# Five supers of keys made ready ahead of two long attentions, with gains from token-free bounds

### Which function is being tuned?

```python
q = (einsum("bld,ed->ble", x, Wq) + bq).reshape(b, l, 16, 8)
k, v = context @ Wk + bk, context @ Wv + bv        # 6272 rows, 16 heads of 8
att = softmax(einsum("blhd,bmhd->blmh", q, k) / sqrt(8), axis=2)
x = x + einsum("blmh,bmhd->blhd", att, v).reshape(b, l, 128) @ Wo + bo
```

### What was edited?

Ten of the 14 key halves of both later long attentions are projected, split and stacked in the two stages ahead of each of them, between the instructions of those stages. Each K unit is one half: a projection on TensorE, a copy on ScalarE, a subtraction on VectorE. The stacking DMAs go out in two batches of 13. Three supers of values (level 1) and four (level 3) are still projected ahead, and the rest stay in the lead-in, where ScalarE copies them out. The gains no longer look at the queries: `LongGains` takes a bound of the keys and a bound of the queries from the weights alone, rounds them to powers of two, and folds the key gain into the weight `Wk`. For level 1 it runs in the first attention, for level 3 in the rope attention and the quantised feed-forward part. The expert stage behind the first of the two stages waits for the stacking DMAs, since the staged parts lie in `ring`.

```diff
-EARLY1 = [4, 2, 4, 2, 0]
-EARLY3 = [2, 1, 1, 0, 4, 0, 2, 2, 2]
+EARLY_SUPERS = 5
+EARLY_STACKS = [(0, 3), (3, 5)]
+EARLY_UNITS = {1: "KKK" "K" "VKVVK" "VKV" "KK" "KV", 3: "K" "K" "K" "KK" "K" "K" "K" "K" "K" "VVV" "V" "V" "VV" "V"}
 MAX_SUPERS = [3, 2, 2]
...
+class LongGains:
...
+    def dve_rows(self, dve):
+
+        v, step, keys = self.mem.nc.vector, self.mem.dve_step, self.keys[0:CTX + 1, :]
+        dve.wait_ge(self.mem.loaded[self.pack], 16)
+        step(v.tensor_scalar(keys.bitcast(I32), self.w("Wk").bitcast(I32), MAGNITUDE_BITS, None, ALU.bitwise_and))
+        v.tensor_scalar(keys, keys, self.mem.ctx_top[:, SUPERS:SUPERS + 1], None, ALU.mult).then_inc(self.rows_set, 1)
+        v.scalar_tensor_tensor(out=self.squares, in0=self.w("Wq"), scalar=C + 0.5, in1=self.w("Wq"),
+                               op0=ALU.mult, op1=ALU.mult).then_inc(self.rows_set, 1)
+        v.tensor_scalar(self.biases, self.mem.w("consts", "ident"), self.w("bq"), self.w("bq"), ALU.mult, ALU.mult)\
+            .then_inc(self.rows_set, 1)
...
+    def pe_bounds(self, pe, bank):
+        nc, ones, ps = self.mem.nc, self.mem.ones, self.mem.psum
+        pe.wait_ge(self.rows_set, 3)
+        nc.tensor.matmul(ps[:, bank, 0:C], ones[0:CTX + 1, :], self.keys[0:CTX + 1, :], start=True, stop=True)
+        nc.tensor.matmul(ps[:, bank, C:2 * C], ones[:, :], self.squares, start=True, stop=False)
+        nc.tensor.matmul(ps[:, bank, C:2 * C], ones[:, :], self.biases, start=False, stop=True)\
+            .then_inc(self.bounds_ready, 1)
+
...
+    def dve_powers(self, dve, bank):
+
+        v, step, ps = self.mem.nc.vector, self.mem.dve_step, self.mem.psum
+        dve.wait_ge(self.bounds_ready, 1)
+        v.tensor_scalar(self.squares, ps[:, bank, C:2 * C], 1e-30, None, ALU.max)
+        step(v.tensor_scalar(self.biases, ps[:, bank, 0:C], 1e-30, None, ALU.max))
+        bits, roots = self.biases.bitcast(I32), self.squares.bitcast(I32)
+        v.tensor_scalar(bits, bits, EXPONENT_BITS, None, ALU.bitwise_and).then_inc(self.powers_ready, 1)
+        step(v.tensor_scalar(roots, roots, 1, EXPONENT_BITS, ALU.logical_shift_right, ALU.bitwise_and))
+        dve.wait_ge(self.powers_ready, 1)
+
+    def dve_keys(self, dve):
+        v, step, keys = self.mem.nc.vector, self.mem.dve_step, self.w("Wk")
+        step(v.reciprocal(self.keys, self.biases))
+        v.scalar_tensor_tensor(out=keys, in0=self.keys[0:CTX + 1, :], scalar=2.0 ** 13, in1=keys,
+                               op0=ALU.mult, op1=ALU.mult).then_inc(self.keys_scaled, 1)
...
+    def dve_gain(self, dve):
+
+        v, step = self.mem.nc.vector, self.mem.dve_step
+        step(v.scalar_tensor_tensor(out=self.squares, in0=self.squares, scalar=2.0 ** 64, in1=self.biases,
+                                    op0=ALU.mult, op1=ALU.mult))
+        step(v.tensor_reduce(self.top, self.squares, AX_X, ALU.max))
+        step(v.tensor_scalar(self.power, self.top, 2 * SCALE * 2.0 ** -13, 1e-30, ALU.mult, ALU.max))
+        bits = self.power.bitcast(I32)
+        step(v.tensor_scalar(bits, bits, EXPONENT_BITS, None, ALU.bitwise_and))
+        v.tensor_scalar(self.exp_gain, self.power, 2.0 ** -7, None, ALU.mult).then_inc(self.gain_ready, 1)
+        v.reciprocal(self.inverse, self.power).then_inc(self.gain_ready, 1)
+        dve.wait_ge(self.gain_ready, 2)
...
+    def pe_column(self, pe, bank):
+
+        pe.wait_ge(self.powers_ready, 1)
+        self.mem.nc.tensor.matmul(self.mem.psum[:, bank, 511:512], self.biases[0:1, :], self.mem.ones[0:1, 0:1],
+                                  start=True, stop=True).then_inc(self.column_ready, 1)
+
+    def dve_column(self, dve, bank):
+        dve.wait_ge(self.column_ready, 1)
+        dve.wait_ge(self.gain_ready, 2)
+        self.mem.dve_step(self.mem.nc.vector.tensor_scalar(
+            self.q_scale, self.mem.psum[:, bank, 511:512], self.inverse, SCALE * 2.0 ** (7 - 13), ALU.mult, ALU.mult))
+
...
+class EarlyUnits:
...
+    def project(self, pe, i):
+        mem, nc, n = self.mem, self.mem.nc, self.numbers[i]
+        if i == 0:
+            pe.wait_ge(mem.ones_row, 2)
+            pe.wait_ge(self.gains.keys_scaled, 1)
+        j = i - len(self.banks)
+        if j >= 0:
+            pe.wait_ge(self.lows if self.kinds[j] == "K" else self.copied, self.numbers[j] + 1)
+        if self.kinds[i] == "K":
+            last = nc.tensor.matmul(self.bank(i)[:, 0:HALF], mem.w(self.pack, "Wk"),
+                                    mem.ctx_t[0:CTX + 1, n * HALF:(n + 1) * HALF], start=True, stop=True)
+        else:
+            for at, t in enumerate(self.tiles(n)):
+                last = nc.tensor.matmul(self.bank(i)[:, at * C:(at + 1) * C], mem.ctx_t[0:CTX + 1, t * 128:(t + 1) * 128],
+                                        mem.w(self.pack, "Wv"), start=True, stop=True)
+        last.then_inc(self.projected, 1)
 
     def pe(self, pe, count):
-        for unit in range(self.units_projected, self.units_projected + count):
...
+        copy = self.mem.nc.scalar.activation
+        for i in range(self.by_act, self.by_act + count):
+            n = self.numbers[i]
+            act.wait_ge(self.projected, i + 1)
+            if self.kinds[i] == "K":
+                copy(self.part(n, 0), self.bank(i)[:, 0:HALF], ACT.Identity).then_inc(self.highs, 1)
...
+    def dve(self, dve, count):
+        of_keys = [i for i, kind in enumerate(self.kinds) if kind == "K"]
+        for n in range(self.by_dve, self.by_dve + count):
+            dve.wait_ge(self.highs, n + 1)
+            self.mem.nc.vector.tensor_tensor(self.part(n, 1), self.bank(of_keys[n])[:, 0:HALF], self.part(n, 0),
+                                             ALU.subtract).then_inc(self.lows, 1)
+        self.by_dve += count
+
+    def stack(self, sp, b):
+        lo, hi = EARLY_STACKS[b]
+        stack = stack_of(self.mem)
+        sp.wait_ge(self.lows, 2 * hi)
+        for g in range(G):
+            for block_row, part in enumerate([0, 1, 0]):
+                sp.dma_start(stack[32 * block_row:32 * block_row + 32, lo:hi, g, :],
+                             self.parts[32 * g:32 * g + 32, lo:hi, part, :]).then_inc(self.stacked[b], 16)
+        sp.dma_start(stack[96:98, lo:hi, :, :], self.mem.dram["bias_rows"][:, lo:hi, :, :]).then_inc(self.stacked[b], 16)
+
...
+                load_pack(mem, sp, "l1x")
...
+                    if t == 44:
+                        gains.pe_bounds(pe, 1)
+
+                gains.pe_column(pe, Y_BANK)
...
+                gains.dve_rows(dve)
+                gains.dve_powers(dve, 1)
+                gains.dve_keys(dve)
+                gains.dve_gain(dve)
...
+                gains.dve_column(dve, Y_BANK)
...
                 pe.wait_ge(mem.value_ones, 2 if level == 3 else 1)
-                pe.wait_ge(mem.loaded[pack], 16)
-                more = iter(afterwards)
-
-                def project_more(n):
-                    for kind, n in islice(more, n):
-                        project(kind, n)
-
-                for kind, n in at_once:
-                    project(kind, n)
-                pe.wait_ge(*dve_done.at("keys_abs"))
-                nc.tensor.matmul(ps[:, 0, 320:321], keys_abs[:, :], mem.ctx_top[:, SUPERS:SUPERS + 1],
-                                 start=True, stop=True).then_inc(*pe_done.mark("key_bound"))
-                pe.wait_ge(*dve_done.at("key_gain"))
+                for n in late_keys[0:2]:
+                    project("K", n)
                 pe.wait_ge(*dve_done.at("xn"))
                 nc.tensor.transpose(ps[0:C, 0, 0:T], mem.xn[:, :], ident[0:T, 0:T]).then_inc(*pe_done.mark("xnT"))
-                project_more(1)
+                project("K", late_keys[2])
                 pe.wait_ge(*dve_done.at("xnT"))
                 nc.tensor.matmul(ps[0:C, 0, 256:320], mem.w(pack, "Wq"), xnT[:, :], start=True, stop=True)\
                     .then_inc(*pe_done.mark("QT"))
-                project_more(1)
-                pe.wait_ge(*dve_done.at("q_top"))
-                nc.tensor.transpose(ps[0:1, 0, 128:256], q_top[:, :], ident).then_inc(*pe_done.mark("q_topT"))
-                project_more(2)
-                pe.wait_ge(*dve_done.at("q_top1"))
-                nc.tensor.matmul(ps[:, 0, 321:322], mem.ones[0:1, :], q_top1[:, :], start=True, stop=True)\
-                    .then_inc(*pe_done.mark("q_top_all"))
-                for kind, n in more:
-                    project(kind, n)
+                for n in late_keys[3:]:
+                    project("K", n)
+                for n in late_values:
+                    project("V", n)
+                pe.wait_ge(*act_done.at("Q_stack"))
                 pe.wait_ge(*dve_done.at("Q_stack"))
-                pe.wait_ge(low_ready, HALVES)
-                if ready < SUPERS:
-                    pe.wait_ge(values_copied, SUPERS - ready)
+                pe.wait_ge(low_ready, len(late_keys))
+                pe.wait_ge(values_copied, len(late_values))
 
...
+                act.wait_ge(*dve_done.at("Q_parts"))
```

(139 more changed lines are left out.)

190 lines of the change are left out of this document (96 added, 94 removed).

### What did one profiled run look like?

How to read it: one execution, slowest core, us unless ns; L and a number is a source line. 1 busy time by engine, 2 the same in 40 slices (tenths; PEclk the granted TensorE clock), 3 DMA queues, 4 the chain that set the end, 5 groups by cost and what they waited for, 6 DMA issues and landing times. The chain is left out here.

```text
span 716.4 us, 12006 instructions
## 1 busy us (share of the span) xinstructions
PE 526.8 (74%) x4773; PEld 328.5 (46%) x4773; DVE 438.0 (61%) x842; ACT 300.3 (42%) x360; POOL 131.6 (18%) x197
## 2 busy tenths in 40 slices
PE   8799967778689998338800882925686878999947
PEld 5456646754245555213400371824573324555536
DVE  7542225456767775444999999464454666777143
ACT  2588852222657766111700730201131373776711
POOL 2201110000000000205598998001000000000000
PEclk9799985795999999556955895955586578999959
DMA  8333380005620000001000030003000566000000
GB/s 213 68 81 70 73 340 14 0 1 115 147 96 2 2 2 2 3 0 46 0 0 0 1 134 0 2 0 118 0 1 0 118 147 276 2 2 2 2 1 3
DMA packets 17158, 37.34 MB, mean 52 GB/s; under 512 B 5679, under 2 KB 15072, under 8 KB 16388
## 3 DMA queue, kind: packets, MB, share of 16 engines
q1 hardware_dynamic: 17040, 36.46, 17.6%
q0 software_dynamic: 64, 0.11, 0.1%
HBM read 21.90 MB, written 0.03 MB: 31 GB/s over the span
## 5 line engine op out<-in xcount | busy, mean ns | idle before, releaser
L246 POOL TENSOR_TENSOR rstd<-rstd,minus_half 64x1 f32<-64x1 f32 x20 | 11.7, 586 | 469.5 <-DVE rstd L254 469.5
L1259 ACT ACTIVATE ring<-psum,l3x_exp_gain 128x1024 f32<-128x1024 f32 x49 | 54.3, 1113 | 26.6 <-PE psum L1167 26.5
L1259 ACT ACTIVATE ring<-psum,l1x_exp_gain 128x1024 f32<-128x1024 f32 x49 | 54.3, 1113 | 24.2 <-PE psum L1167 24.2
L1181 PE MATMUL psum<-ring,values 128*32 128x128 f32 x1568 | 62.7, 279 | 0.4 <-ACT ring L1259 0.4
L711 ACT ACTIVATE ring<-psum,l0x_key_scale 128x1024 f32<-128x1024 f32 x49 | 52.2, 1113 | 8.2 <-PE psum L607 7.9
L1181 PEld LDWEIGHTS psum<-ring,values 128*32 128x32 f32 x1568 | 37.0, 109 | 24.8 <-issue 19.6
L1415 DVE TENSOR_REDUCE l3x_tops<-psum 128x1 f32<-128x448 f32 x64 | 36.3, 618 | 9.4 <-PE psum L1156 9.4
L1415 DVE TENSOR_REDUCE l1x_tops<-psum 128x1 f32<-128x448 f32 x64 | 36.3, 618 | 9.4 <-PE psum L1156 9.4
L2951 DVE MAX8 l2x_best<-values 128x8 f32<-128x6272 f32 x6 | 40.1, 6691 | 0.1
L2959 DVE MATCH_REPLACE8 values<-l2x_best,values 128x6272 f32<-128x6272 f32 x6 | 40.1, 6676 | 0.0
L2809 PE MATMUL psum<-ring,l2x_refuse 128*128 128x512 bf16 (+1 forms) x13 | 5.2, 402 | 40.5 <-ACT ring L2892 40.5
(11 more groups left out here) (766 smaller groups left out, 1089.4 us busy)
## 6 DMA issues: line engine op xcount, KB each, us to landing
wide<-experts SPq DMA_DIRECT2D x72, 112.0 KB
wide<-experts SPq DMA_DIRECT2D x106, 56.0 KB, 2.0
experts<-in_experts SPq DMA_DIRECT2D x1, 4608.0 KB, 13.5
experts<-in_experts SPq DMA_DIRECT2D x1, 4096.0 KB, 14.9
ring<-in_ctx_tiles SPq DMA_DIRECT2D x1, 2352.0 KB, 9.2
experts<-in_experts SPq DMA_DIRECT2D x1, 2048.0 KB, 7.8
ctx_t<-in_ctx_t SPq DMA_DIRECT2D x3, 672.0 KB, 7.5
w_l0a<-in_l2x SPq DMA_DIRECT2D x1, 1079.5 KB, 5.0
```

What stands on the lines that cost most here:

```text
L1181: last = nc.tensor.matmul(ps[32 * quarter:32 * quarter + 32, O_BANK, 128 * half:128 * half + 128], mem.values[:, at:at + 32], probs[:, t % ...
L1259: nc.scalar.activation(probs[:, t % PROBS, :].rearrange("p (b n) -> p b n", b=2), ps[:, pair:pair + 2, :], ACT.Exp, scale=exp_gain[:, :]). ...
```

### How long did it take before?

| what | value |
|---|---|
| median of three runs | 722.91 us (722.7 to 726.71) |
| the profiled execution's own time | 718.33 us |
| span of the profile | 716.4 us |
| TensorE busy | 526.8 us (74%) |
| VectorE busy | 438.0 us (61%) |
| ScalarE busy | 300.3 us (42%) |
| mean granted TensorE clock | 0.805 |

### Did it help?

Run time went down by 3.6%.

The changed kernel takes 696.28 us (median of four, 695.31 to 702.97) where the kernel before takes 723.18 us (median of four, 722.7 to 726.71). The ratio is 0.9638, with a 95% interval from 0.957 to 0.9705: 26.9 us or 3.6% faster. Ratios in this text leave out disturbed executions, so a ratio need not be the quotient of the medians beside it.

The account below looks back on a forecast made before the run. The lead-ins before the first scores of long attentions 1 and 3 were taken to lie on the path that sets the end; 26 us off, less 9 and 3 us, gives 14 us, or 709 us, 8 in 10 between 699 and 719.

Parts of the forecast that it names:

- The direction and the mechanism: Long attentions 1 and 3: no score starts before the key halves are out; faster by over 1%, chance 0.78.
- 26 us off the lead-ins: Lead-ins of levels 1 and 3, 28.0 and 30.4 us, fall to some 16 us each: 12 + 14 us off.
- 9 us for the moved work in the stages ahead: Stages ahead: twenty subtractions mostly fit VectorE's waits; 20 halves replace 12 value units before token-chain transposes and products: 9 us.
- 3 us for the gains: Chains that compute the gains: 3 us added.
- the price of the values left in the lead-in of level 1: Level 1 lead-in: four supers of values instead of one, about 11 us of projections on TensorE.
- The lead-in of level 1 was put at 16 us: Level 1 lead-in: about 5 + 11 us of projections, with a last copy some 16 us, from 28.0 us.
- the price of a super of values: Lead-ins, TensorE: one super of values takes 2.75 us.
- The lead-in of level 3, forecast at 16 us: Level 3 lead-in: about 6 + 8 us of projections, with a last copy some 16 us, from 30.4 us.
- The feared way to the other side: Stages ahead: VectorE waits at each early subtraction, all twenty cost over 1.6 us, lead-in values run slow; about 726 us.

### Why was the prediction wrong in size?

The main cause of the measured gain is that the lead-ins of the two long attentions, the stretches in front of their first scores, became 31 us shorter in sum: from 28.4 to 29.8 us down to 12.5 to 12.6 us in level 1, and from 30.6 us down to 16.0 to 16.1 us in level 3. Two things did that, and they overlap: ten of the 14 key halves left each lead-in, and the gains no longer wait for the queries.

Moving the keys is nearly enough by itself. With the keys moved and the chain for the query gain put back, the kernel took 701.63 us beside 722.69 us of the kernel before and had lead-ins of 16.0 and 16.7 us: some 20 of the 26.9 us. Dropping that chain then brings only 2 to 5 us more (701.63 us against one time of 699.3 us in the same series and the median of 696.28 us). The other way round the share is less certain. With the gains from the weights alone and all keys left in the lead-ins, the kernel had lead-ins of 21.5 and 22.5 us and took 713.49 us beside 725.31 us of the kernel before and 696.77 us of the changed one: 11.8 us without moving a key. In another series its two short times were 705.3 us, 17 us under the kernel before and 6 us over the changed one. Some 6 us of that difference lie in the clock of the transformer experts: they took 42.4 us at a granted clock of 0.62 in a profile of the first of these two series, and 36.7 us at 0.80 in the kernel before, with the same work for TensorE. So the keys add 6 to 17 us to the gains; and since the kernel with the gains alone also has the query copies back in front of the low parts on VectorE, a part of that may be the order of the copies, which was not tried alone.

The direction and the mechanism were right: the lead-in is on the path, and taking keys out of it ends it earlier. The sizes of several terms were wrong. The forecast was 26 us off the lead-ins, less 9 us for the moved work in the stages ahead, less 3 us for the gains: 14 us. The profiles show 31, 3 and 6 us, or 22 us; the rest of their 24.5 us lies in the top-k attention (1.2 us) and behind the lead-ins. Two steps failed so that the time came out too long: the 9 us for the moved work, and the price of the values left in the lead-in of level 1. The price of the gains failed the other way. Point by point:

- **The lead-in of level 1 was put at 16 us and became 12.6.** The step that failed is the price of a super of values (896 keys), 2.75 us, taken from a single row of the profile of before, in a stretch with a granted clock of 0.61 (176.5 to 179.3 us). Four supers took 6.41 us, 1.60 us each, in a lead-in with the full clock (1.00) all the way, where it had been 0.70 before. That is 4.6 us of the 11 us forecast for them. The lead-in of level 3, forecast at 16 us, is 16.0 us (30.6 before), at a clock of 0.68. That match is part luck: its three supers took 6.20 us for the 8 us forecast, and its four halves 7.0 us for 6 us.
- **The moved work was to cost 9 us in the stages ahead and cost 3.** This was the largest error. The local attention paid 4.4 us and the experts of block 0 paid 2.6 us. But `stage_rwkv`, into which ten key halves and six units of values were put, became 3.6 us shorter in the mean of the profiles. Before, values were projected in large groups right in front of a transpose of the token chain, and the chain stood behind them. The rows of the kernel before: the tokens are ready on VectorE, and the transpose follows 2.9 us and 3.4 us later (110.77 + 0.34 to 114.00, and 124.61 + 0.34 to 128.36).

```profile
110.77 0.34 DVE L266 TENSOR_SCALAR l0a_a<-xn,moments,rstd 64x128 f32<-64x128 f32 x1 [0.66 <-POOL rstd L246]
...
114.00 0.27 PE L1517 MATMUL psum<-w_consts,l0a_a 64*128 64x64 f32 x1
...
124.61 0.34 DVE L266 TENSOR_SCALAR l0a_c<-l0a_x,moments,rstd 64x128 f32<-64x128 f32 x1 [0.66 <-POOL rstd L246]
...
128.36 0.27 PE L1530 MATMUL psum<-w_consts,l0a_c 64*128 64x64 f32 x1
```

The timeline of the changed kernel has the first group of three halves, an early subtraction, and the same two pairs; the waits are 1.4 and 0.6 us.

```profile
113.27 4.82 PE L417 MATMUL psum<-ctx_t,w_l1x 97*128 97x448 f32 x6 [3.52 <-PEq L613]
115.71 0.62 DVE L448 TENSOR_TENSOR ring<-psum,ring 128x448 f16<-128x448 f32 x1 [0.21 <-ACT ring L436]
116.25 0.33 DVE L269 TENSOR_SCALAR l0a_a<-xn,moments,rstd 64x128 f32<-64x128 f32 x1
118.02 0.37 PE L1613 MATMUL psum<-w_consts,l0a_a 64*128 64x64 f32 x1
130.58 0.34 DVE L269 TENSOR_SCALAR l0a_c<-l0a_x,moments,rstd 64x128 f32<-64x128 f32 x1
131.50 0.27 PE L1627 MATMUL psum<-w_consts,l0a_c 64*128 64x64 f32 x1
```

The forecast had the first row of the old group before it (6.20 us for four units) and counted the new units against it only in total, not by what stands in front of each transpose. The subtraction itself, 0.62 us, fits into the wait for the square root on GpSimd. The clock of that stage rose as well, from 0.69 and 0.56 in the two profiles of before to 0.73 to 0.75 in the three of after. A profile of the kernel with the gains alone, which has the old groups, says how much the clock is worth: there the stage took 26.0 us at a clock of 0.71, and the transposes still followed 2.2 and 3.1 us after the tokens. So at a like clock the new order is 1 to 2 us shorter at most, with four units more in it; the rest of the 3.6 us goes with the slow clock of one profile of before. Counted that way the moved work cost 5 to 6 us, still less than 9.

What the other two stages paid for can be read as well. The experts of block 0 begin late: their first VectorE instruction comes 2.96 us after the tokens were written at 137.67 + 0.28 us, where it took 0.39 us before. The first 13 stacking DMAs are issued by SyncE within `stage_rwkv`, and it was at them until 140.31 us, 0.6 us before that instruction (in a second profile until 140.18 us, again 0.6 us before). So the wait for that issuing fits the 2.6 us; no run tried it apart.

```profile
130.48 8.98 SPq L458 DMA_DIRECT2D wide<-ring  x12
139.51 0.80 SPq L460 DMA_DIRECT2D wide<-in_bias_rows  x1
140.92 0.29 DVE L255 BATCH_NORM_STATS2 stats<-x 64x6 f32<-64x128 f32 x1 [2.96 <-PEq L1603]
```

In the local attention ScalarE now has key copies in front of its exponential, and the load of the table for it, 1.28 us, which ran at 490.48 us in the kernel before, 8 us ahead of need, stands on the chain. The scores are ready at 491.88 us and the exponential starts at 493.35 us; before it started at once (499.77 to 499.81 us). That is 1.4 of the 4.4 us.

```profile
492.05 1.28 ACT L2048 ACT_TABLE_LOAD   x1
```

- **The gains were to cost 3 us and cost 5.7, all in the first attention,** whose last write started at 107.0 and 106.0 us before and at 111.9 to 112.4 us after. Some 1 us of it is VectorE, which finishes the gain before it copies the last sums out: the copy starts 0.8 us after the last exponential before (96.35 + 3.12 to 100.24) and 1.8 us after it now (102.86 + 1.11 to 105.81).

```profile
96.35 3.12 ACT L711 ACTIVATE ring<-psum,l0x_key_scale 128x1024 f32<-128x1024 f32 x3 [0.32 <-PE psum L607]
...
100.24 0.42 DVE L844 COPY l0x_weighed<-psum 128x256 f32<-128x256 f32 x1 [8.38 <-PE psum L616]
```

```profile
102.86 1.11 ACT L843 ACTIVATE ring<-psum,l0x_key_scale 128x1024 f32<-128x1024 f32 x1 [0.63 <-PE psum L736]
...
105.81 0.42 DVE L980 COPY l0x_weighed<-psum 128x256 f32<-128x256 f32 x1
```

  The rest lies ahead of it. The last scale of the keys came at 94.30 us instead of 91.63 us, in a stage whose transfers now share the queue with the early load of the weights; whether that load did it was not tried. From that scale to the end of the last exponential it then took 9.7 us instead of 7.8 us, at a granted clock of 0.82 instead of 1.00. The price itself varies: in the profiles of the two other kernels that have these gains the last write of the first attention starts at 109.9 us (chain for the query gain put back) and at 111.0 us (all keys in the lead-ins). So 3 to 6 us is what the runs show.
- **The feared way to the other side, VectorE waiting at every early subtraction so that all twenty cost over 1.6 us each, and 726 us, did not come.** The stages ahead together grew by 3 us, and no stage by more than 4.4 us.
- **The rest is the base of the count.** The forecast's lengths came from an execution of 716.4 us; a second one of the same kernel took 723.9 us. The changed kernel's three profiles save 20.8 us against the first and 24.5 us against the mean of the two; the timed medians save 26.9 us.

On the clock, the kernel before shows two levels in its lead-in of level 1: three key halves took 4.85 us in a stretch with a granted clock of 0.50 (166.5 to 171.3 us), and two took 1.67 us in one with 1.00 (178.8 to 180.9 us), 1.62 against 0.84 us each. The Trainium skill, page "TensorE: Matmul & The Clock Gate", section "Part 1: The HAM clock gate", states two rates, 1.2 and 2.4 GHz, and the trace agrees with it.

### What carries over to other kernels?

Work that depends only on weights and inputs can leave a serial lead-in for earlier stages. To price it there, look at what will stand right in front of each instruction of the serial chain, on every engine and on the queue that issues the DMAs, and not only at how much is added in total. In `stage_rwkv` small units between the steps of the chain cost no more than the large groups that they replaced, though four more were put in; in the local attention seven key halves in place of four units of values cost 4.4 us. A scale taken from a bound of the weights instead of a maximum of the data took two round trips through TensorE out of a lead-in. Only the scale of the keys was needed to make the keys early: with the chain for the queries put back the keys could stay where they were moved.

### What did the hardware show that was not expected?

The same program differed by 7.5 us between two profiled executions (716.4 and 723.9 us), almost all of it in two stages. `stage_rwkv` took 27.1 us at a mean granted clock of 0.69 in one and 30.7 us at 0.56 in the other, and long attention 1 took 132.0 and 136.2 us. In the changed kernel `stage_rwkv` took 25.2 to 25.3 us in three profiles. The first scores of level 1, the same instructions, took 28.3 us at a clock of 0.64 in one execution of the changed kernel and 26.4 us at 0.94 in another:

```profile
173.50:199.90 26.40, 19.61 (x89) 7.74 (x90) 18.89 (x28) 16.46 (x19) 0.00 (x0) 0.94 0.27 82
```

The same section of the Trainium skill calls the slow stretch at the start of a kernel variable between runs of one kernel. These pairs show the like in the middle of a program. Other stages repeat: the top-k attention took 164.9 us in both profiles of the kernel before. So one profile of this kernel gives a stage to 2 to 4 us only where its clock differs between executions.
